# Window offsets of the counting loop: one packed word for two steps instead of one word for each

## The chip, the cores and the metric

The kernel runs on one core of one Trainium2 chip, as one program that computes four graph layers one after the other. The metric is the device time of one execution in microseconds (us). Beside it stands a profile: the trace of one execution, with what each engine did and when. The engines are PE (TensorE, matmuls), DVE (VectorE), ACT (ScalarE), POOL (GpSimd) and SP (SyncE, which here only issues transfers).

## What is computed

The input is a node table `x` (1875 nodes x 256), 60,000 edges (`src`, `dst`, sorted by `dst`) and two edge types (2 and 8 kinds). Cut to what matters, the reference is

```python
x = _layernorm(x + _L0_gnn_ref(x, ..., src, dst, edge_type_8), axis=-1)   # attention over edges, 8 relations
x = _layernorm(x + _L1_gnn_ref(x, src, dst, edge_type_2, ...), axis=-1)   # agg = segment_sum(msgs[src], dst), 2 relations
x = _layernorm(x + _L2_gnn_ref(x, edge_index, ...), axis=-1)              # twice: segment_sum(xp[src], dst) / count
x = _layernorm(x + _L3_gnn_ref(x, edge_index, ...), axis=-1)
```

The first layer needs, for every edge, a row of a table of transformed nodes (gathered by source and edge type), a softmax over the edges of each destination, and a weighted sum. The second and third layers sum messages over edges. They do not gather rows: the kernel first counts how many edges run from each source to each destination (one table for each of the two edge types), and later multiplies the messages by that table of counts.

## The kernel before

The table of counts is the tile `adjacency` (name `ADJ` in the code: 128 partitions, 2 types, 118 windows of 240 columns, 16-bit integers). It is built in a walk of 586 steps, here called the counting loop. A step takes 128 sorted edges that fall into one window of 16 destinations, and four engines share it:

- DVE makes two one-hot tiles for the step, one of the source's low part (`onehots`, L954, 128 columns) and one of type, destination in the window and source's high part (L955, 480 columns).
- PE multiplies the two (L1497): the product is the 128 x 480 block of counts of this step, in one of four PSUM banks.
- ACT copies the block to SBUF as 16-bit integers (L578).
- DVE adds the block into `adjacency` at the step's window (`add_step`, L961). The window differs from step to step and is known only at run time, so the column where the block goes is read from a register.

DVE works eight steps ahead with the one-hots: in the loop, step u does the add of step u and then the one-hots of step u + 8. The loop has 18 turns of 32 steps, and 10 steps are left after it. At the head of each turn DVE loads the columns of the turn's 32 steps from the table `OFF` into registers (the helper `offsets`, whose load instruction has the line L331), then copies the one-hot keys of the turn into a small tile (L974), and then runs the 32 steps. The ten last steps have a load of their own. `OFF` is made by one DVE instruction ahead of the loop (L949): the window's number of each step times 240, as 32-bit integers.

The same helper `offsets` loads words elsewhere: PE loads 20 words at a time for the score part ahead of the counting loop (L1452, from `adjacency`) and four at a time in the weighted sum behind it (L1543, from `arena`); SP loads eight at a time (L409).

Each add waits for two semaphores: `a_ev` (ACT has copied this step's block) and `a_add` (the add before it has ended).

While the counting loop runs, the rows for the first layer are gathered. POOL issues 469 gathers of 128 rows each (L508), 67 batches of seven, into three slots in turn. SP stores each finished batch to DRAM (L385). ACT takes four columns out of each finished batch (`collect`, L541); 49 of the 67 collects stand in ACT's program between its copies of the counting loop, at fixed steps, one about every 12 steps, and one behind the loop; a collect waits until its batch has landed, and ACT's later copies wait behind it. POOL may go on to a slot's next batch when the batch before it in that slot has been stored and collected. After the counting loop and the last collect, DVE waits for the stores (L988 to L990), and the softmax over the edges begins.

## Time and profile before

| | us |
|---|---|
| median of 3 runs (lowest, highest) | 1996.43 (1991.94, 2006.88) |
| the profiled execution, whole | 1987.23 |
| span of its trace, first to last instruction | 1985.5 |
| DVE busy, share of the span | 1130.0 (57%) |
| POOL busy, share of the span | 602.2 (30%) |
| PE busy, share of the span | 1455.1 (73%) |

The counting loop takes the stretch from 354 to 895 us of the span, the last gather ends at 899.6, and the softmax part begins at 906. Times in the trace are counted from the start of the span. A row of the view in order of time gives start, duration, engine, line and operation, what it writes and reads, and in brackets how long the engine had been idle before it and what ended that; "issue" there means that nothing which the profile shows was waited for. Register operations and the loads into registers run on an engine's sequencer (DVEq, PEldq, SPq) and don't count as busy time. DVE instructions overlap by some tens of nanoseconds, so a step is read from start to start.

### The profile page before, as it was taken

The numbers are of one execution on the slowest core, as the hardware profiler recorded it, in microseconds if no ns is written. First come the engines' busy times: TensorE is split into PE (matmuls) and PEld (weight loads), VectorE is DVE, ScalarE is ACT, GpSimd is POOL, SyncE is SP. The second block draws the span as 40 slices with busy tenths as digits, with TensorE's granted clock in tenths as the row PEclk, the third lists the DMA queues.
The fourth block names the chain that finished last, engine by engine and source line by source line (L and its number), as shares of the span: only waits on it lengthen the run. The fifth ranks groups of instructions, "written<-read, shape, count | busy, mean of one in ns | idle before, by whom it ended". The sixth has DMA issues, their size and how long they took to land.

```text
span 1985.5 us, 21737 instructions
## 1 busy us (share of the span) xinstructions
PE 1455.1 (73%) x5426; PEld 750.2 (38%) x5426; DVE 1130.0 (57%) x2924; ACT 770.8 (39%) x1160; POOL 602.2 (30%) x517
## 2 busy tenths in 40 slices
PE   5598997776546555552069999698998789889740
PEld 2354654211101111111057777454444444554530
DVE  5221222799868878776879988650441450440537
ACT  1024765576545555550010000136773337157012
POOL 0102777688888888870000000000000000000014
PEclk9798555755555555555569999798999889989875
DMA  5723666545545554552048888000000100000013
GB/s 210 68 106 137 199 196 217 172 129 170 171 158 174 166 175 156 174 171 91 0 176 289 278 267 264 1 0 23 1 1 1 32 1 1 1 1 1 12 50 72
DMA packets 98139, 223.93 MB, mean 113 GB/s; under 512 B 32984, under 2 KB 57476, under 8 KB 97540
## 3 DMA queue, kind: packets, MB, share of 16 engines
q1 hardware_dynamic: 74084, 158.00, 24.0%
q0 software_dynamic: 23968, 64.77, 12.1%
q8 instruction: 54, 0.88, 0.2%
q14 instruction: 33, 0.27, 0.0%
HBM read 140.09 MB, written 82.63 MB: 112 GB/s over the span
## 4 chain that ended last, share of the span: by engine, by line
PE 54%; POOL 19%; DVE 13%; issue 7%; DMA 2%; ACT 2%; SPq 1%; DVEq 0%; POOLq 0%; ACTq 0%
POOL arena L508 19%; PE bank L1610 15%; PE bank L1549 11%; PE bank L1427 5%; PE bank L1460 4%; PE bank L1446 3%; PE bank L1630 2%; DVE arena L1029 2%; PE bank L1682 2%; PE bank L1594 2%; PE bank L1679 1%; DVE adjacency L961 1%; PE bank L1578 1%; SPq L369 1%; PE bank L1487 1%
## 5 line engine op out<-in xcount | busy, mean ns | idle before, releaser
L508 POOL DMA_INDIRECT arena<-feat_table,arena x469 | 565.1, 1205 | 268.3 <-issue 141.1
L1497 PE MATMUL bank<-arena 128*128 128x480 f16 x586 | 315.7, 564 | 212.5 <-DVE arena L955 106.3
L516 POOL DMA_INDIRECT arena<-al_table,edge_ends x15 | 14.3, 957 | 1030.1 <-DMA al_table<-arena 1025.8
L578 ACT ACTIVATE arena<-bank 128x480 uint16<-128x480 f32 x586 | 298.3, 590 | 59.4 <-PE bank L1497 57.5
L1610 PE MATMUL bank<-arena 128*128 128x472 f16 x1440 | 294.9, 369 | 12.0 <-DVE arena L1179 8.1
L961 DVE TENSOR_TENSOR adjacency<-adjacency,arena 128x480 uint16 x586 | 232.3, 396 | 58.9 <-ACT arena L578 52.9
L1497 PEld LDWEIGHTS bank<-arena 128*128 128x128 f16 x586 | 60.7, 104 | 467.9 <-DVE arena L955 270.9
L1549 PE MATMUL bank<-arena 128*128 x966 | 228.2, 391 | 0.8 <-issue 0.3
L1610 PEld LDWEIGHTS bank<-arena 128*128 128x128 bf16 x1440 | 142.7, 99 | 164.0 <-issue 18.3
L955 DVE TENSOR_SCALAR arena<-iota,arena 128x480 f16<-128x480 f16 x586 | 197.5, 337 | 0.0
L1549 PEld LDWEIGHTS bank<-arena 128*128 128x128 f32 x966 | 174.6, 190 | 54.6 <-issue 33.3
L1088 DVE TENSOR_TENSOR arena<-arena 128x1024 f32<-128x1024 f32 x118 | 140.3, 1213 | 18.7 <-DMA arena<-edge_rows 18.4
L954 DVE TENSOR_SCALAR arena<-iota,arena 128x128 f16<-128x128 f16 x586 | 143.3, 244 | 0.0
L686 ACT ACTIVATE arena<-adjacency 128x1888 f16<-128x1888 uint16 x30 | 108.9, 3629 | 50.2 <-PE bank L1610 50.2
L1427 PE MATMUL bank<-arena 128*128 128x512 f32 x240 | 110.0, 613 | 22.9 <-ACT arena L530 19.8
L647 ACT ACTIVATE arena<-adjacency 128x1888 f16<-128x1888 uint16 x30 | 108.9, 3635 | 34.6 <-PE bank L1610 34.6
L608 ACT ACTIVATE ln_rstd<-ln_mean_var 128x15 f32<-128x15 f32 x3 | 0.6, 215 | 269.4 <-DVE ln_mean_var L1137 269.4
L1200 DVE COPY arena<-bank 128x472 f32<-128x472 f32 x12 | 7.0, 642 | 149.6 <-PE bank L1610 149.6
L530 ACT ACTIVATE arena<-bank 128x512 f32<-128x512 f32 x60 | 35.8, 597 | 142.8 <-PE bank L1427 114.2
L555 ACT ACTIVATE arena<-bank 128x512 f16<-128x512 f32 x128 | 67.3, 599 | 48.5 <-PE bank L1448 28.2
L541 ACT ACTIVATE arena<-arena 128x28 f32<-128x28 f32 x67 | 15.2, 226 | 182.5 <-DMA arena<-feat_table,arena 182.5
L1460 PE MATMUL bank<-arena 128*128 x588 | 75.1, 189 | 11.4 <-issue 10.4
(285 smaller groups left out, 1593.3 us busy)
## 6 DMA issues: line engine op xcount, KB each, us to landing
edge_rows<-arena SPq DMA_DIRECT2D x67, 910.0 KB, 4.1
arena<-edge_rows SPq DMA_DIRECT2D x117, 520.0 KB, 4.6
feat_table<-arena SPq DMA_DIRECT2D x60, 256.0 KB, 2.2
arena<-feat_table,arena POOLq DMA_INDIRECT x469
arena<-in_w SPq DMA_DIRECT2D x1, 2048.0 KB, 9.8
arena<-in_xT SPq DMA_DIRECT2D x1, 1920.0 KB, 18.4
arena<-in_x SPq DMA_DIRECT2D x1, 1792.0 KB
xt_table<-arena SPq DMA_DIRECT2D x3, 528.0 KB, 3.2
```

The source lines that it names most:

```text
L508: g.indirect_dma_start(out=SLOT[k][:, j, :], out_offset=None, in_=feat_t, in_offset=bass.IndirectOffsetOnAxis(ap=IE[:, GB * b + j:GB * b + ...
L578: a.activation(EV[st % AS].rearrange("p r k -> p (r k)"), PS[4 + st % 4][:, 0:R2 * KW], ACT.Copy)\
L647: a.activation(chunk(CH1, c % 2, wide), ADJ[:, r, :].rearrange("p (n s) -> p n s", s=SH)[:, :, sh], ACT.Copy).then_inc(s["chunk_ready"], 1)
L954: v.tensor_scalar(OHS[st % AS], iota128[:, :], lo, None, ALU.is_equal)
L955: v.tensor_scalar(OHK[st % AS], iota480[:, :], key, None, ALU.is_equal).then_inc(s["a_oh"], 1)
L961: v.tensor_tensor(dst, dst, EV[st % AS], ALU.add).then_inc(s["a_add"], 1)
L1088: v.tensor_tensor(rows, rows, al, ALU.mult).then_inc(s["r_wgt"], 1)
L1427: ins = mm(PS[c][:, :], XT0[:, k, P * t:P * (t + 1)], W0[:, k, 512 * c:512 * (c + 1)], start=(k == 0), stop=(k == 1))
L1460: ins = mm(PS[4 + g % 2][:, 3 * H * k:3 * H * (k + 1)], KO[g % 3][:, lo:lo + P], ERW[:, bass.ds(offs[k], 3 * H)], start=True, stop=True)
L1497: mm(PS[4 + st % 4][:, 0:R2 * KW], OHS[st % AS], OHK[st % AS], start=True, stop=True).then_inc(s["a_mm"], 1)
L1549: mm(BANKS[:, bass.ds(out_at, D)], OHR[:, (st // RG) % ORING, P * (st % RG):P * (st % RG + 1)], FBf[:, bass.ds(places[st % RK] >> 12, D)], ...
L1610: ins = mm(PS[4 * fo + j][:, 0:CW], m[:, P * fo:P * (fo + 1)], ch[:, CW * j:CW * (j + 1)], start=(c == 0 and q == 0), stop=(c == n - 1 and ...
```

## The change

The table of offsets holds one word for two steps: the column of the even step in the low 15 bits, that of the odd step in the bits above. A column is at most 240 x 117 = 28,080, which fits 15 bits. DVE makes the table with three instructions in place of one (a multiply in place over the windows' numbers, a shift of the odd ones, an or with the even ones), loads 16 words in place of 32 at the head of a turn (5 in place of 10 after the loop), and takes the two columns of a word apart with a register operation for each: an and for the even step, a shift for the odd one.

```diff
@@ -76,6 +76,8 @@
 RSTEPS = E // P + NT
 RB = 4
 RK, PACK = 4, 4096
+OPACK = 2 ** 15
+assert STEPS % 2 == 0 and AU % 2 == 0 and KW * WINS < OPACK
 RBLK = -(-TILES // RB)
 RRING = 32
 NRB = RRING // RB
@@ -231,7 +233,9 @@
         SELR = EARLY[:, SB0 + 4 * Q:SB0 + 4 * Q + GR * RSTEPS].rearrange("p (g s) -> p g s", g=GR)
 
         SLO, KEY, DJ, IDX, WS, IOT = (ar(o, STEPS) for o in (A_SLO, A_KEY, A_DJ, A_IDX, A_WS, A_IOT))
-        OFF = ar(A_WI, STEPS).bitcast(I32)
+        OFF = ar(A_WI, STEPS // 2).bitcast(I32)
+        WSI = ar(A_WS, STEPS).bitcast(I32)
+        WSI2 = WSI.rearrange("p (n k) -> p n k", k=2)
         SEL = ar(A_SEL, GR, STEPS)
         Fl = ar(A_F, 4, Q)
         DST = Fl[:, 2, :].rearrange("p (g e) -> p g e", g=GR)
@@ -946,8 +950,20 @@
                 if c >= 2:
                     dve.wait_ge(s["sc_mm"], c - 1)
                 v.tensor_scalar(SELT[0:n, c % 2, :], IOT[0:n, 0:Q], TCOL[0:n, c:c + 1], None, ALU.is_equal).then_inc(s["selt"], 1)
-            link(v.tensor_scalar(OFF, WS, float(KW), None, ALU.mult))
-
+            link(v.tensor_scalar(WSI, WS, float(KW), None, ALU.mult))
+            link(v.tensor_single_scalar(OFF, WSI2[:, :, 1], 15, ALU.logical_shift_left))
+            link(v.tensor_tensor(OFF, OFF, WSI2[:, :, 0], ALU.bitwise_or))
+
+
+            def pair_offsets(step, n):
+
+                low = KW * (WINS - 1)
+                pairs = offsets(DVE, step, n // 2, low * (OPACK + 1))
+                at = []
+                for pair in pairs:
+                    for half in (pair & (OPACK - 1), pair >> 15):
+                        at.append(nc.s_assert_within(half, 0, low, skip_runtime_bounds_check_because="a window's number times its width"))
+                return at
 
             def onehots(st, lo, key):
 
@@ -968,7 +984,7 @@
             for st in range(AS):
                 onehots(st, *step_cols(st))
             with dve.Fori(0, A_N) as i:
-                offs = offsets(DVE, i * AU, AU, KW * (WINS - 1))
+                offs = pair_offsets(i * (AU // 2), AU)
 
                 dve.wait_ge(s["a_oh"], i * AU + AS)
                 v.tensor_copy(SK, SLO_KEY[:, :, bass.ds(i * AU + AS, AU)]).then_inc(s["turn_cols"], 1)
@@ -976,7 +992,7 @@
                 for u in range(AU):
                     add_step(i, u, offs[u])
                     onehots(AS + u, SK[:, 0, u:u + 1], SK[:, 1, u:u + 1])
-            offs = offsets(DVE, A_N * AU, STEPS - A_N * AU, KW * (WINS - 1))
+            offs = pair_offsets(A_N * AU // 2, STEPS - A_N * AU)
             for st in range(A_N * AU, STEPS):
                 add_step(0, st, offs[st - A_N * AU])
                 if st + AS < STEPS:
```

The program of the other four engines is the same, instruction for instruction. What stands on DVE's queue is shown at three places; the names in the rows are tiles, "ISA" is an instruction that works on registers for the address of the next one, and REGISTER_ALU is one operation on registers.

The first place is the head of a turn of the loop, on DVE. Before:

```order
L970 ISA
L331 TENSOR_LOAD arena
L973 REGISTER_ALU
L974 ISA [waits a_oh]
L974 COPY arena<-arena 128x64
L975 REGISTER_ALU
L958 REGISTER_ALU [waits turn_cols]
L961 ISA [waits a_add,a_ev]
L961 TENSOR_TENSOR adjacency<-adjacency,arena 128x2x240
```

And with the change:

```order
L986 ISA
L335 TENSOR_LOAD arena
L989 ISA
L990 ISA [waits a_oh]
L990 COPY arena<-arena 128x64
L991 REGISTER_ALU
L974 REGISTER_ALU [waits turn_cols]
L977 REGISTER_ALU [waits a_add,a_ev]
L977 ISA
L977 TENSOR_TENSOR adjacency<-adjacency,arena 128x2x240
```

Between the load and the first add there is one register operation more (L977), one has become an ISA instruction (L989), and the wait for ACT's copy now stands on the new register operation.

The second place is the inside of a turn, on DVE: two steps, from the add of an odd step on. Before, each step reads alike:

```order
L954 TENSOR_SCALAR arena<-iota,arena 128x128
L955 TENSOR_SCALAR arena<-iota,arena 128x480
L958 REGISTER_ALU
L961 ISA [waits a_add,a_ev]
L961 TENSOR_TENSOR adjacency<-adjacency,arena 128x2x240
```

With the change, an odd step and the even step after it:

```order
L974 REGISTER_ALU
L977 ISA [waits a_add,a_ev]
L977 TENSOR_TENSOR adjacency<-adjacency,arena 128x2x240
L970 TENSOR_SCALAR arena<-iota,arena 128x128
L971 TENSOR_SCALAR arena<-iota,arena 128x480
L974 REGISTER_ALU
L977 REGISTER_ALU [waits a_add,a_ev]
L977 ISA
L977 TENSOR_TENSOR adjacency<-adjacency,arena 128x2x240
```

The odd step's shift has gone into the ISA instruction that it had before; the even step's and has become a row of its own, behind the waits and ahead of the add.

The third place is the end of the setup, on DVE, ahead of the first one-hots. Before:

```order
L948 TENSOR_SCALAR arena<-arena,step_tile 74x512 [waits sc_mm]
L949 TENSOR_SCALAR arena<-arena 128x586
L954 TENSOR_SCALAR arena<-iota,arena 128x128 [waits a_add,dve_link]
L955 TENSOR_SCALAR arena<-iota,arena 128x480
```

With the change:

```order
L952 TENSOR_SCALAR arena<-arena,step_tile 74x512 [waits sc_mm]
L953 TENSOR_SCALAR arena<-arena 128x586
L954 TENSOR_SCALAR arena<-arena 128x293 [waits dve_link]
L955 TENSOR_TENSOR arena<-arena 128x293 [waits dve_link]
L970 TENSOR_SCALAR arena<-iota,arena 128x128 [waits a_add,dve_link]
L971 TENSOR_SCALAR arena<-iota,arena 128x480
```

Two instructions of 293 columns stand between the multiply and the first one-hots.

## Rows read from the trace of the kernel before

**Rows 1.** The page's part 4: shares of the last chain by line.

```profile
POOL arena L508 19%; PE bank L1610 15%; PE bank L1549 11%; PE bank L1427 5%; PE bank L1460 4%; PE bank L1446 3%; PE bank L1630 2%; DVE arena L1029 2%; PE bank L1682 2%; PE bank L1594 2%; PE bank L1679 1%; DVE adjacency L961 1%; PE bank L1578 1%; SPq L369 1%; PE bank L1487 1%
```

**Rows 2.** Groups by line, POOL, 424 to 900 us: busy, mean | idle, releasers.

```profile
L508 POOL DMA_INDIRECT arena<-feat_table,arena x300 | 385.3, 1284 | 91.4 <-issue 90.8 <-ACT arena L541 0.6
```

**Rows 3.** The same view for DVE, in the same stretch.

```profile
L961 DVE TENSOR_TENSOR adjacency<-adjacency,arena 128x480 uint16 x512 | 202.8, 396 | 54.9 <-ACT arena L578 49.6 <-DVE arena L974 4.0 <-DVE adjacency L961 1.2
...
L974 DVE COPY arena<-arena 128x64 f32 x15 | 2.9, 197 | 33.1 <-issue 33.1
```

**Rows 4.** Waits, POOL, 340 to 910 us: total us, times, longest.

```profile
POOL arena L508 <- ACT arena L541: 9.4, 5, 5.6
```

**Rows 5.** Timeline, POOL: single gathers, with the first and last long one.

```profile
395.54 1.16 POOL L508 DMA_INDIRECT arena<-feat_table,arena  x1 [2.52 <-ACT arena L541]
...
407.30 7.46 POOL L508 DMA_INDIRECT arena<-feat_table,arena  x1 [0.30 <-issue]
...
432.05 8.94 POOL L508 DMA_INDIRECT arena<-feat_table,arena  x1 [0.30 <-ACT arena L541]
441.29 0.95 POOL L508 DMA_INDIRECT arena<-feat_table,arena  x1 [0.30 <-issue]
...
461.21 1.17 POOL L508 DMA_INDIRECT arena<-feat_table,arena  x1 [0.30 <-issue]
462.68 4.53 POOL L508 DMA_INDIRECT arena<-feat_table,arena  x1 [0.30 <-issue]
...
878.29 3.05 POOL L508 DMA_INDIRECT arena<-feat_table,arena  x1 [0.30 <-issue]
```

**Rows 6.** Timeline, DVE: the end of one turn and the head of the next.

```profile
438.62 0.40 DVE L961 TENSOR_TENSOR adjacency<-adjacency,arena 128x480 uint16 x1
...
439.35 0.40 DVE L961 TENSOR_TENSOR adjacency<-adjacency,arena 128x480 uint16 x1
...
439.83 0.33 DVE L955 TENSOR_SCALAR arena<-iota,arena 128x480 f16<-128x480 f16 x1
442.15 0.20 DVE L974 COPY arena<-arena 128x64 f32 x1 [1.99 <-issue]
442.64 0.41 DVE L961 TENSOR_TENSOR adjacency<-adjacency,arena 128x480 uint16 x1 [0.29 <-DVE arena L974]
```

**Rows 7.** Chain in order of time, 895 to 910 us, around the last gather.

```profile
898.65 2.90 DMA arena<-feat_table,arena
...
901.56 4.81 DMA edge_rows<-arena
```

**Rows 8.** Timeline, DVE: two of the last adds, and what follows them.

```profile
890.09 0.41 DVE L961 TENSOR_TENSOR adjacency<-adjacency,arena 128x480 uint16 x1 [0.20 <-DVE adjacency L961]
890.70 0.41 DVE L961 TENSOR_TENSOR adjacency<-adjacency,arena 128x480 uint16 x1 [0.20 <-DVE adjacency L961]
...
894.50 0.27 DVE L985 MEMSET arena<- 128x256 f32 x1
```

**Rows 9.** Loads into registers, L331 and L409: count, ns min/median/max, first and last start.

```profile
L331 PEldq TENSOR_LOAD <-arena x121: 329/333/782, 1016.6 to 1250.6; - x121
L331 PEldq TENSOR_LOAD <-adjacency x32: 1357/1374/2880, 189.1 to 330.5; - x32
L331 DVEq TENSOR_LOAD <-arena x19: 1601/2105/3761, 356.2 to 885.6; - x19
...
L409 SPq TENSOR_LOAD <-scores x14: 522/528/799, 1016.9 to 1226.7; - x14
```

**Rows 10.** Register operations, L958, L961 and L970, in the same form.

```profile
L958 DVEq ALU_OP  x558: 40/40/40, 359.1 to 884.8; - x186
...
L961 DVEq FUSED_REGOPS  x586: 46/46/52, 362.2 to 893.9; - x196
...
L970 DVEq FUSED_REGOPS  x18: 85/85/85, 356.0 to 856.0; - x18
```

**Rows 11.** Timeline, DVE: the setup's last part, the first add, and a later instruction.

```profile
354.49 0.46 DVE L949 TENSOR_SCALAR arena<-arena 128x586 int32<-128x586 f32 x1
...
362.31 0.41 DVE L961 TENSOR_TENSOR adjacency<-adjacency,arena 128x480 uint16 x1 [3.26 <-ACT arena L578]
...
907.80 0.69 DVE L996 TENSOR_TENSOR arena<-arena 128x508 f32<-128x508 f32 x1
```

## The prediction

> **What bounds the kernel now.** I read the chain that ended last first. Its largest line is POOL's gathers, 19% of the span, while DVE's add, the instruction that uses the offsets, holds 1% [rows 1]. Both belong to the stretch from 354 to 900 us, so the question is which of the two ends that stretch. The groups by line of 424 to 900 us answer it. POOL's gathers are busy for 385.3 us and idle for 91.4, of which 90.8 is its own issue (0.30 between two gathers) and 0.6 is a wait for ACT [rows 2]: POOL does nothing but gather there. DVE's add was preceded by 54.9 us of idle time, 49.6 of them until ACT had copied a block, and the copy at the head of a turn by 33.1 us of "issue" [rows 3]. DVE waits, POOL doesn't. DVE waits for ACT because ACT stands in a collect, and the collect waits for a gather to land.
>
> The end says the same. The last add is over before 894.50, while the last gather starts at 898.65, lands 2.90 us later and is stored until 906.37 (901.56 + 4.81), and only then does the softmax begin [rows 7, 8]. In the whole stretch from 340 us on POOL waited for ACT 9.4 us in five places [rows 4], the last one above 1 us at 395.54 [rows 5]. Up to there DVE's steps hold POOL back through ACT's collects; from there POOL runs on its own.
>
> The timelines show one more thing. A gather takes 0.95 us where DVE stands still and 1.17 where it works, and fourteen gathers, from the one at 407.30 to the one at 878.29, take over 2 us, 82.1 us in sum [rows 5]. The one at 432.05 takes 8.94 and ends at 440.99; DVE's last instruction of the turn ended at 440.16 (439.83 + 0.33) [rows 5, 6]. So POOL froze and came free 0.83 us after DVE stopped. All fourteen are alike, but for the last but one: each ends 0.82 or 0.83 us after the end of a DVE instruction behind which DVE paused, six of them at the head of a turn, the others where DVE waited for ACT. After DVE restarts (442.64, rows 6) the next freeze begins some 16 to 20 us later (462.68, rows 5).
>
> **What the change removes.** At a turn's head DVE's engine is idle for 1.99 us ahead of the copy and for 0.29 ahead of the add [rows 6]; from the last add of the old turn to the first of the new one it is 442.64 - 439.35 = 3.29 us, where a step takes 439.35 - 438.62 = 0.73: 2.56 us extra. The load of 32 words is 2.105 us of it [rows 9]. No load of 16 words is in the trace. PE loads 4 words in 0.333 us and 20 in 1.374, SP 8 in 0.528, DVE 32 in 2.105 and, in its shortest load, that of the ten last steps, 10 in 1.601 [rows 9]. From 4 to 20 words a word costs (1.374 - 0.333)/16 = 0.065 us, from 20 to 32 (2.105 - 1.374)/12 = 0.061; by these 16 words take 1.374 - 4 x 0.065 = 1.11. From 10 to 32 on DVE alone a word costs 0.023, and 16 words take 1.74. Below 0.528, SP's eight words, it can't be. I take 1.1, since four sizes lie on that line and one doesn't: 1.0 us less per turn, with the ends 0.37 and 1.58.
>
> **What it adds at the head of a turn.** One register operation, and one that becomes an ISA instruction. The operation itself is 0.040, the longest ISA form here 0.085 [rows 10]; between two of the last adds, where only register work and semaphores stand, the idle time is 0.20 [rows 8], so one operation with its issue is between 0.04 and 0.20. I take 0.1 (two or three such things fit into the 0.20), and 0.05 for the other (0.085 - 0.040). A turn's head gets shorter by 1.0 - 0.15 = 0.85 us (ends: 0.37 - 0.25 = 0.12 and 1.58 - 0.09 = 1.49). There are 17 heads inside the loop: 14.5 us of DVE's time (2 to 25). The first load lies under the first one-hots, and the add behind it waits 3.26 us for ACT anyway [rows 11].
>
> **What it adds to a step.** The even step's and stands between its wait and its add. Where no one-hots lie between, two adds follow each other at 890.70 - 890.09 = 0.61 us [rows 8], and that is all that the semaphore, the register work and the add itself need; in the loop a step takes 0.73 because the engine also runs the one-hots. So 0.12 us of register work per step is covered, and 0.1 costs nothing. At 0.20, 0.08 in each of 288 even steps would show: 23 us of DVE's time, which lies under the 54.9 us that DVE waits [rows 3]. The shift inside the odd step's ISA instruction can add 0.04 (0.085 against 0.046, rows 10) and is covered too.
>
> **What it adds ahead of the loop.** Two instructions of 293 columns: below the 0.46 of the multiply over 586 columns and the 0.69 of a two-input instruction over 508 [rows 11], with their semaphores at most 1.3 us. They push the first one-hots back, but the first add waits 3.26 us for ACT, whose first block waits for PE. Hidden; uncovered it would be 1.3 us, once.
>
> **The sum.** DVE gets 14.5 us faster, and the question is what the end makes of it. Up to 395.54 it counts: one head of a turn lies ahead of POOL's last real wait, so POOL starts 0.85 us earlier. After that POOL sets the end, and what DVE saves turns into waiting: it reaches the next collect 0.85 us earlier, POOL has had 0.85 us less of DVE's pause, and so the wait for ACT is 0.85 us longer. DVE's busy time, in which gathers take 1.17 us or freeze, is the same, and the freezes are set by how long DVE runs on without a pause, which is 32 steps as before. The 15 heads of 33.1 us [rows 3] give up 12.8 us, and the 54.9 grow to about 68. The time falls by 0.85, rounded to 1: 1987.2 - 1 = 1986.2 for the profiled execution. The median of the runs is 9.2 us above that execution, so the sum stands at 1995 beside the 1996.4.
>
> The Trainium skill, page "SBUF — State Buffer", section "Who interferes with whom", says that DVE and GpSimd share one pair of ports, held for a whole instruction, and that the later of the two blocks fully. By that rule POOL would gather only in DVE's pauses, and each microsecond taken from a pause is one that DVE has to wait again elsewhere: no gain, and a loss where a pause gets too short. The frozen gathers (8.94 us, free 0.83 after DVE's end) agree; those of 1.17 us beside a working DVE do not block fully.
>
> **The rivals.**
>
> *The gain arrives.* If POOL isn't the bound but only looks so, because each freeze ends when DVE pauses, and DVE pauses sooner, then all 17 heads count: 1995 - 13.7 = 1981 (at the load's short end 1971). For it: six of the fourteen freezes do end at a head. Against it: between two heads lie the same 32 steps, and a freeze begins some 16 to 20 us into them, so it lasts as long as before.
>
> *The pause gets too short (slower).* A frozen gather comes free and ends 0.83 us into a pause; the pause ahead of the copy shrinks from 1.99 to about 1.04 us (1.99 - 1.0 + 0.05). Should the load take less than 0.9 us, the pause would be under 0.83 us, and the six freezes that end at a head might go on into the next turn. A freeze costs 82.1/14 - 0.95 = 4.9 us on the average; six more of them are 29 us: 2025. Against it: 16 words would have to load at much less than 0.06 us each, and POOL probably needs only the beginning of a pause. The Trainium skill's rule above, taken strictly, speaks for this one.
>
> *The load doesn't get shorter.* If a load costs by something else than its words, the heads get 0.15 us longer, 2.6 us in all, under DVE's waits: 1996. Against it stand the four sizes in rows 9.
>
> **Chances.** The giveback, 1995: 70%, with its own range of 1987 to 2003, since the freezes' places can shift by one or two of 4.9 us either way. The gain arrives, 1981: 18%. The load stays, 1996: 6%. The pause too short, 2025: 6%. The range from 1980 to 2006 holds the first (nearly 64 of its 70), the third (5) and about 11 of the second's 18. A difference under 1% (20 us) can hardly be told from none for this kernel, whose three runs lie 15 us apart. Faster by over 1% (below 1976.5) takes the second rival at its far end: 4%. Slower by over 1% (above 2016) is the pause too short, in most of its cases: 5%. Within 1%: 91%.
>
> **What would show it.** The loads of the loop near 1.1 us in place of 2.1, and the idle time ahead of the copy near 1.0. The step at 0.73 as before. POOL's idle time with almost no wait for ACT after 400 us, and DVE's wait for ACT's copy grown from 55 to about 68 us. The last gather near 899, within some 8 us. The prediction is wrong if DVE's waits for ACT stay at 55 us and the last gather moves ahead by the 14 us, or if freezes run on past the head of a turn.

## The result, and the profile after

| | before | after |
|---|---|---|
| median of 10 runs (lowest, highest), us | 1994.71 (1984.18, 2006.88) | 1929.85 (1925.43, 1935.82) |
| ratio to before, 95% interval | | 0.9669 (0.9644 to 0.9695) |
| profiled execution, us | 1987.23 | 1927.66 |
| span of its trace, us | 1985.5 | 1925.9 |

The kernel became 3.3% faster: 65 us, where 1 us was forecast; DVE's shorter heads of turns had been put at 14.5 us in all, most of it given back as waiting. In the changed kernel the lines have moved: POOL's gather is L512 (before L508), the add L977 (L961), the copy at a turn's head L990 (L974), ACT's copy L582 (L578), its collect L545 (L541), the load L335 (L331).

First the small things, which came as forecast. The loads and the register operations of DVE's sequencer, after (count, ns min/median/max, first and last start):

```profile
L335 DVEq TENSOR_LOAD <-arena x19: 993/1102/2623, 356.6 to 826.4; - x19
...
L977 DVEq FUSED_REGOPS  x586: 46/72/113, 361.8 to 834.9; - x196
L977 DVEq ALU_OP  x293: 40/45/50, 361.7 to 834.3; - x147
```

A load takes 1.10 us instead of 2.105 [rows 9], and every second step has one more operation of 0.045 us. The timeline of DVE, after, over one turn's end and the next head:

```profile
412.53 0.39 DVE L977 TENSOR_TENSOR adjacency<-adjacency,arena 128x480 uint16 x1
...
413.01 0.33 DVE L971 TENSOR_SCALAR arena<-iota,arena 128x480 f16<-128x480 f16 x1
414.38 0.19 DVE L990 COPY arena<-arena 128x64 f32 x1 [1.05 <-issue]
414.94 0.41 DVE L977 TENSOR_TENSOR adjacency<-adjacency,arena 128x480 uint16 x1 [0.36 <-DVE arena L990]
```

From the last add to the first of the next turn it is 2.41 us; it was 3.29 [rows 6]. So this head gives 0.88 us.

Now the large thing. The gathers of POOL, after, in the view by line, and below them the groups by line of 424 to 840 us, POOL and then DVE (busy, mean | idle before, by releaser):

```profile
L512 POOL DMA_INDIRECT arena<-feat_table,arena x469: 941/1157/1586, 184.9 to 839.7; - x157
```

```profile
L512 POOL DMA_INDIRECT arena<-feat_table,arena x295 | 327.9, 1112 | 89.9 <-issue 86.2 <-ACT arena L545 3.7
```

```profile
L977 DVE TENSOR_TENSOR adjacency<-adjacency,arena 128x480 uint16 x510 | 202.5, 397 | 11.0 <-DVE arena L990 5.1 <-ACT arena L582 4.4 <-DVE adjacency L977 1.6
...
L990 DVE COPY arena<-arena 128x64 f32 x15 | 3.4, 226 | 19.5 <-issue 19.5
```

The longest gather takes 1.59 us. Not one of the fourteen that took up to 8.94 us [rows 5] is left, and a gather takes 1112 ns on the average instead of 1284 [rows 2]. DVE waits for ACT's copy 4.4 us instead of 49.6 [rows 3]. On the page, before and after in this order, POOL's busy time falls by 58.4 us:

```profile
L508 POOL DMA_INDIRECT arena<-feat_table,arena x469 | 565.1, 1205 | 268.3 <-issue 141.1
```

```profile
L512 POOL DMA_INDIRECT arena<-feat_table,arena x469 | 506.7, 1080 | 268.6 <-issue 137.4
```

That is the gain. Fourteen gathers of 82.1 us in sum would at 1.17 each be 16.4, so 65.7 us of standstill are gone; some 7 come back, because DVE pauses less, at its heads (19.5 us of "issue" instead of 33.1) and above all for ACT (4.4 instead of 49.6), so that more gathers lie beside a working DVE. Before, the last gather started at 898.65 [rows 7]; after, it starts at 839.7, 58.9 us earlier, and the span is 59.6 us shorter. The end of the loop is now nearly even between the engines (timeline of DVE, after; the wait is for the last batch's store):

```profile
835.09 0.41 DVE L977 TENSOR_TENSOR adjacency<-adjacency,arena 128x480 uint16 x1 [0.26 <-DVE adjacency L977]
835.62 0.27 DVE L1001 MEMSET arena<- 128x256 f32 x1
847.58 0.06 DVE L1006 MEMSET cnt<- 128x1 f32 x1 [11.69 <-DMA edge_rows<-arena]
```

Below, a gather over 2 us is called a freeze. The question is why they vanished.

### The profile page after: what moved, and what is told of

It reads as the page before. It is cut to its first block, busy times and chain, and to the rows that moved or that the text cites. A ratio compares the mean times of both kernels' runs of the same rounds, so it can differ in the third digit from the quotient of the medians.

```text
span 1925.9 us, 22032 instructions
## 1 busy us (share of the span) xinstructions
PE 1469.7 (76%) x5426; PEld 749.3 (39%) x5426; DVE 1132.1 (59%) x2926; ACT 796.1 (41%) x1160; POOL 543.9 (28%) x517
## 4 chain that ended last, share of the span: by engine, by line
PE 56%; DVE 18%; issue 11%; POOL 7%; DMA 2%; ACT 2%; SPq 1%; DVEq 1%; POOLq 0%; ACTq 0%
PE bank L1626 15%; PE bank L1565 12%; POOL arena L512 7%; PE bank L1443 5%; PE bank L1476 4%; PE bank L1462 3%; DVE arena L970 3%; PE bank L1646 2%; DVE arena L971 2%; DVE arena L1045 2%; PE bank L1698 2%; DVE adjacency L977 2%; PE bank L1610 2%; PE bank L1695 1%; PE bank L1684 1%
## 5 line engine op out<-in xcount | busy, mean ns | idle before, releaser
L512 POOL DMA_INDIRECT arena<-feat_table,arena x469 | 506.7, 1080 | 268.6 <-issue 137.4
L1513 PE MATMUL bank<-arena 128*128 128x480 f16 x586 | 332.0, 572 | 137.0 <-DVE arena L971 118.1
L582 ACT ACTIVATE arena<-bank 128x480 uint16<-128x480 f32 x586 | 324.0, 577 | 113.7 <-PE bank L1513 110.6
L977 DVE TENSOR_TENSOR adjacency<-adjacency,arena 128x480 uint16 x586 | 232.5, 397 | 14.8 <-ACT arena L582 7.1
L970 DVE TENSOR_SCALAR arena<-iota,arena 128x128 f16<-128x128 f16 x586 | 142.0, 242 | 0.0
L1111 DVE TENSOR_TENSOR arena<-iota,arena 128x1024 f32<-128x1024 f16 (+1 forms) x61 | 73.7, 1210 | 13.0 <-PE bank L1565 12.8
```

The source lines that it names most:

```text
L512: g.indirect_dma_start(out=SLOT[k][:, j, :], out_offset=None, in_=feat_t, in_offset=bass.IndirectOffsetOnAxis(ap=IE[:, GB * b + j:GB * b + ...
L582: a.activation(EV[st % AS].rearrange("p r k -> p (r k)"), PS[4 + st % 4][:, 0:R2 * KW], ACT.Copy)\
L970: v.tensor_scalar(OHS[st % AS], iota128[:, :], lo, None, ALU.is_equal)
L977: v.tensor_tensor(dst, dst, EV[st % AS], ALU.add).then_inc(s["a_add"], 1)
L1513: mm(PS[4 + st % 4][:, 0:R2 * KW], OHS[st % AS], OHK[st % AS], start=True, stop=True).then_inc(s["a_mm"], 1)
```

## The experiments

"Before" in a call is the unchanged kernel measured beside the runs. Its median differs from call to call (1998.1, 1991.4, 1984.6, 1968.1 us), so each kernel goes by its ratio to its own. The runs are called e1 to e16, as in their labels. Freezes are counted in the one profiled execution of each kernel; how many the others had no trace shows. Of each edit the lines that matter are shown, and `...` stands for text left out.

### The two halves of the change apart

Two runs take one half each. The short load without unpacking: the odd step uses its pair's word plus 240, so its counts go to wrong windows.

```diff
-                for half in (pair & (OPACK - 1), pair >> 15):
-                    at.append(...)
+                at += [pair, pair + KW]
```

> The short load alone: 16 words are loaded at the head of a turn as in the change, but no step takes a word apart. The even step uses the word as it is, the odd step the next window (word + 240, a constant that folds into the address), so the blocks of the odd steps are added at a wrong window and the counts are wrong; the work per step is that of the kernel before. Theory A (a gap inside the turn): the gatherers' freezes went away because the register work that the change puts behind the even step's wait uses up the step's cover, so that once in a turn, near its eighth step, DVE's engine runs dry for 0.03 us and lets POOL through. Then the short load alone keeps the step's cover, the step's gaps stay away, a dozen gathers of over 2 us stay, and the time is 1990 us (1980 to 2000), as my prediction's giveback had it. Theory B (the shorter pause): it is the pause of 1.05 us in place of 1.99 at the head, by which POOL and DVE meet in another phase. Then no gather is over 2 us and the time is near 1927.

Measured: 1964.0 us, ratio 0.985 (0.979 to 0.991). Six freezes are left, where theory A had a dozen and theory B none, and the time lies between theirs. The longest freeze takes 9.67 us:

```profile
L512 POOL DMA_INDIRECT arena<-feat_table,arena x469: 942/1104/9674, 188.6 to 870.5; - x157
```

The unpacking without the short load: 32 words as before, those of odd steps shifted by 15 in the table and back in the register.

```diff
+                words = offsets(DVE, step, n, low * OPACK)
+                for e, o in zip(words[0::2], words[1::2]):
+                    for half in (e & (OPACK - 1), o >> 15):
```

> The register work alone: 32 words are loaded as in the kernel before, the odd steps' words stand shifted by 15 bits in the table, and each step takes its word apart as in the change (an and behind the even step's wait, a shift in the odd step's address instruction). Theory A (a gap inside the turn): steps longer than 0.74 us near the eighth step of a turn as with the change, no or few gathers over 2 us, and DVE's steps set the end; the heads of the turns are as long as before, 0.87 us longer than with the change, so 1930 + 17 x 0.87 = 1945 us (1938 to 1955). Theory B (the shorter pause): the pause of 1.99 us is back, so the freezes are, and the time is 1995 or a little more.

Measured: 1943.4 us, ratio 0.973 (0.967 to 0.979); loads of 2.105 us as before, and no freeze. Theory A had 1945 and theory B 1995, so the shorter pause isn't needed:

```profile
L513 POOL DMA_INDIRECT arena<-feat_table,arena x469 | 505.2, 1077 | 277.5 <-issue 134.4
...
L513 POOL DMA_INDIRECT arena<-feat_table,arena x469: 942/1156/1432, 191.5 to 848.3; - x157
```

The larger part is the part that was to cost nothing: the register operations. A counter-test keeps them all and moves them out of the way: each half is computed one step early, behind the previous add, so nothing but the wait stands ahead of an add.

```diff
                     add_step(i, u, offs[u])
+                    if u + 1 < AU:
+                        v.compute_val(offs[u + 1])
```

> The change with the register work moved off the add's path: each step's half is taken out of its word (and or shift) right behind the add of the step before, ahead of that step's one-hots, while DVE's sequencer would otherwise wait. Loads and pauses are those of the change. Theory A (a gap inside the turn): the step has its cover back, DVE runs through a turn without a gap, the freezes are back, and the time is 1990 us (1975 to 2000). Theory B (the shorter pause): no freezes, 1927 us.

Measured: 1967.6 us, ratio 0.987 (0.981 to 0.993), with six freezes up to 8.94 us; the time is that of the short load alone, and neither 1990 nor 1927. So the operations act by where they stand: between the wait and the add.

### A gap in DVE's stream?

Why there? In the trace of the changed kernel every turn has a stretched step, u = 7, by 0.03 us, and most have a second right behind it, by 0.2 to 0.26. Theory A was that this short standstill lets POOL out of the freeze. Only the first is DVE's own: its add is released late by its register work. In the second DVE's one-hot takes 0.53 us instead of 0.33, beside the end of a gather that went first, as the fifth turn shows (timeline, POOL and then DVE):

```profile
470.70 1.17 POOL L512 DMA_INDIRECT arena<-feat_table,arena  x1 [0.30 <-issue]
472.17 0.95 POOL L512 DMA_INDIRECT arena<-feat_table,arena  x1 [0.30 <-issue]
```

```profile
470.64 0.40 DVE L977 TENSOR_TENSOR adjacency<-adjacency,arena 128x480 uint16 x1
...
471.86 0.33 DVE L971 TENSOR_SCALAR arena<-iota,arena 128x480 f16<-128x480 f16 x1
472.15 0.46 DVE L977 TENSOR_TENSOR adjacency<-adjacency,arena 128x480 uint16 x1
...
472.69 0.53 DVE L971 TENSOR_SCALAR arena<-iota,arena 128x480 f16<-128x480 f16 x1
```

The gather that starts 0.06 us behind an add waits (1.17); the one that starts 0.02 behind doesn't (0.95), and then the one-hot at its end takes 0.2 more.

Three runs put waits that are long satisfied into the kernel before, to make a gap by hand.

```diff
+                    if u == 8:
+                        for _ in range(3):
+                            dve.wait_ge(s["consts"], 1)
                     add_step(i, u, offs[u])
```

> The kernel before with one gap made by hand: ahead of the add of the ninth step of each turn, DVE's sequencer runs three more waits on a semaphore that has long been set (0.07 us each by the distance of such a wait to the next register operation, 0.2 in all, of which the step covers 0.12). Nothing else is changed. Theory A (a gap inside the turn): a gap of some 0.08 us once a turn is enough; few or no gathers over 2 us, and the time is that of the kernel before with the freezes gone and DVE in command: 1945 us (1938 to 1955). Theory B (the shorter pause): 1995 us, the freezes as before.

Measured: 1990.5 us, ratio 0.997 (0.993 to 1.001), 12 freezes. No step at u = 8 got longer: the waits lay beside the running add. With ten of them:

> The kernel before with ten waits, all long satisfied, ahead of the add of the ninth step (u = 8) of every turn: the three of the earlier run were too few to show as a gap. Offsets, load and head are those of before. Theory A (a freeze needs some 20 steps without a gap in VectorE's stream, so that one short gap in the turn ends them): a step of about 0.9 to 1.1 us stands at u = 8 of every turn, 0 to 2 gathers over 2 us instead of 14, and about 1945 us where before is 1996. Theory B (the freezes go with the length of the pause at the turn's head): 12 to 14 gathers over 2 us as before, and 1995 to 2002 us.

Measured: 1988.4 us, ratio 1.001 (0.997 to 1.006), 12 freezes, and again no step got longer. With six, written behind the wait for the add before:

```diff
                 dve.wait_ge(s["a_add"], i * AU + (st + 1))
+                if st == 8:
+                    for _ in range(6):
+                        dve.wait_ge(s["consts"], 1)
```

> The kernel before with six satisfied waits at u = 8 of every turn, now between the wait for the add before and the add itself, where nothing covers them: in the earlier run the ten waits stood ahead of that wait and lay beside the running add, so that no gap came of them. The step should be 0.85 to 1.1 us long at u = 8. Theory A (a gap in the middle of the turn ends the long gathers): 0 to 2 gathers over 2 us, and 1940 to 1950 us where before is 1992 to 1998. Theory C (it is the register work in every second step, which leaves less slack between VectorE's instructions, gap or no gap): 10 to 14 gathers over 2 us remain and the time is 1988 to 2002 us.

Measured: 1986.6 us beside 1984.6, but its four runs lie between 1950.4 and 1993.6, so the time says nothing; 13 freezes. The program runs these waits ahead of that for the add, so they were hidden once more; what moved is a stretched step of 0.2 us at u = 30, again a one-hot of some 0.53 us, and many freezes end beside it. All three say nothing on theory A at u = 8. Put into the kernel with early halves, ahead of the add of u = 8, ten waits did make a gap (u = 7 longer by 0.14 us; in most turns u = 9, too, by 0.19):

> The change with both halves of a word computed behind the add before (the run that had 6 freezes and 1967 us), and the same ten satisfied waits ahead of the add of u = 8. Theory A: the gap is back and does what the register work behind the wait did: 0 to 1 gathers over 2 us and 1927 to 1937 us. Theory B (it mattered that the register work stands in every second step): about 6 gathers over 2 us, 1967 to 1972 us.

Measured: 1929.9 us, ratio 0.970 (0.963 to 0.976), with one freeze of 2.32 us, where 1967.6 stood without the gap. That was as theory A says, and two runs with other lengths of turn were to check it.

```diff
-AU = 32
+AU = 16
```

> The kernel before, unpacked, with turns of 16 steps instead of 32 on all engines: 36 loads of 16 words (1.10 us each) instead of 18 of 32 (2.1 us), so the heads together take about 14 us more of VectorE's time (17 more heads of 1.6 us, less 17 us of load). Theory A: no stretch of VectorE's stream reaches 20 steps without a gap, so 0 or 1 gathers over 2 us; the 50 us of the freezes less 14 us of heads: about 1955 to 1965 us. Theory B (freezes go with the head's length and number, not with the stretch between): some 6 remain, and with the 14 us the time is 1978 to 1995 us.

Measured, for the unpacked kernel with turns of 16: 1939.9 us, ratio 0.976 (0.970 to 0.982), no freeze, though the loads together are no shorter. The count is theory A's; the time is 15 us below its range. In no trace with turns of 32 did a freeze begin before u = 17; here DVE stands still after every 16 steps.

> The change with turns of 64 steps: 9 loads of 32 words in place of 18 of 16, half as many heads. If the stream is gapless for over 20 steps at some place of each turn (theory A, and one hiccup in a turn as now), the freezes come back: 6 to 14 gathers over 2 us and 1955 to 1985 us. If the odd steps' register work is what ends them wherever it stands (theory B), none comes back and VectorE saves about 5 us of heads: 1922 to 1927 us.

Measured, for the changed kernel with turns of 64: 1929.2 us, ratio 0.970 (0.964 to 0.976), and no freeze. Theory A had 6 to 14 here: between u = 9 and u = 47 there are 38 steps with no stretched one. Its rival hit the mechanism. The saving of 5 us didn't come; a head now waits 5.3 us, though its load takes 2.1 (waits of DVE in this kernel: total us, times, longest):

```profile
DVE arena L990 <- issue: 42.6, 8, 6.2
```

At the first of these heads most of the rest lies ahead of the load, between the branch at a turn's end and the first operation of the next (DVE's sequencer, 408 to 414 us; the last two numbers are the start):

```profile
L986 DVEq COMPARE_BRANCH  x1: 68/68/68, 409.0 to 409.0; - x1
L986 DVEq FUSED_REGOPS  x1: 85/85/85, 412.5 to 412.5; - x1
```

In the kernel before, these two stand 0.3 us apart (439.4 and 439.7). What DVE's sequencer does in the 3.4 us no view shows.

### The register operation itself

A pair of runs separates the gap from the operations. The first takes early only the halves of steps 6 to 10, which removes the stretched step; the second takes early all but those.

```diff
+                    if 6 <= u + 1 <= 10:
+                        v.compute_val(offs[u + 1])
```

```diff
+                    if u + 1 < AU and not 6 <= u + 1 <= 10:
+                        v.compute_val(offs[u + 1])
```

> The change, with the halves of steps 6 to 10 alone computed a step early, so that the stretched step at u = 7 should go; in all other steps the register work stands behind the wait, as in the change. Theory A: no gap in the turn, so about 6 gathers over 2 us and 1960 to 1970 us, as with all halves early. Theory C: no gather over 2 us and 1924 to 1930 us.

Measured: 1927.7 us, ratio 0.975 (0.965 to 0.985). No stretched step at u = 7 or 8, and no freeze:

```profile
L512 POOL DMA_INDIRECT arena<-feat_table,arena x469: 940/1162/1549, 183.5 to 842.1; - x157
L977 DVEq ALU_OP  x239: 40/45/50, 362.7 to 836.7; - x120
```

> The other half of the pair: all halves a step early but those of steps 6 to 10, so that the stretched step at u = 7 should stay and the rest of the turn has its slack back. Theory A: 0 to 1 gathers over 2 us, 1925 to 1935 us. Theory C: about 6 gathers over 2 us, 1960 to 1970 us.

Measured: 1947.2 us, ratio 0.982 (0.969 to 0.996); three of the four runs took 1947 to 1948 us and one 1928.5. The profiled one, of 1947.1, has 7 freezes, which begin at u = 17 to 23 and end at u = 26, each in a one-hot of 0.54 us. The stretched step that was to stay at u = 7 is not there, so this run doesn't test theory A, and its time lies between the two theories. The first run of the pair decides: with no stretched step at u = 7 or 8 there is no freeze, so the gap isn't needed in the changed kernel. But e6 shows that a gap there goes nearly as far with the operations moved away, and in the changed kernel both are present.

Then the operation alone, in the kernel before: 32 plain words, and in every second step an "and" that leaves the offset as it is.

```diff
+                for u in range(AU):
+                    if u % 2 == 0:
+                        offs[u] = nc.s_assert_within(offs[u] & 32767, 0, low, ...)
```

> The kernel before, its 32 words unpacked, with one register operation that changes nothing (offset and 32767) in every second step, between the wait for the add before and the add. Nothing else of the change is in it. Theory C (that operation alone takes the long gathers away): 0 gathers over 2 us and 1938 to 1948 us, as the unpacking with unshortened loads gave 1943.4. If it needs the packed words' shift in the other steps too: 6 or more long gathers, 1960 us and over.

Measured: 1939.9 us, ratio 0.987 (0.982 to 0.992), no freeze, though here, too, each turn has a stretched step, u = 27. With `u % 2 == 0 and u < 16`, in the first half of each turn alone:

> The same operation in the even steps of the first half of each turn alone (u = 0 to 14). If it acts only at its own steps (C, local): the long gathers, which begin at u = 17 to 28, stay: 10 to 14 of them, 1985 to 2000 us. If it starts a count of some 20 steps anew (C, count): from u = 14 to the turn's end are 17 steps, so 0 to 2 long gathers, 1938 to 1950 us.

Measured: 1958.1 us, ratio 0.996 (0.992 to 1.000): nine freezes, 43.7 us, all begun at u = 19 or later: the "local" case in kind, though the time is 27 us under its range, in a call whose before took 1968.1. The timeline of POOL there, second turn (a gather's row: start, us, [idle before]):

```profile
400.84 1.17 POOL L508 DMA_INDIRECT arena<-feat_table,arena  x1 [0.30 <-issue]
402.32 1.16 POOL L508 DMA_INDIRECT arena<-feat_table,arena  x1 [0.30 <-issue]
403.79 8.21 POOL L508 DMA_INDIRECT arena<-feat_table,arena  x1 [0.30 <-issue]
412.30 0.95 POOL L508 DMA_INDIRECT arena<-feat_table,arena  x1 [0.30 <-issue]
```

With `u % 2 == 0 and u >= 16`, in the second half alone:

> The same operation in the even steps of the second half of each turn alone (u = 16 to 30). If it acts at its own steps (C, local), no gather over 2 us begins, since they began at u = 17 to 28: 0 to 1, and 1938 to 1948 us. If a stretch of 16 steps without it is what loads a freeze that then breaks out, 6 or more remain and 1965 us or over.

Measured: 1934.8 us, ratio 0.984 (0.979 to 0.989), and no freeze, as the "local" case had it. Its register operations are these, eight in a turn, and its gathers:

```profile
L961 DVEq ALU_OP  x144: 45/45/50, 373.3 to 835.9; - x144
...
L508 POOL DMA_INDIRECT arena<-feat_table,arena x469: 940/1162/1444, 183.0 to 842.5; - x157
```

In this kernel no step from u = 2 on is stretched in any turn behind the first, and still POOL runs through to the turn's end. The timeline of POOL over its third turn, fourteen gathers in a row of which five stand here:

```profile
472.08 1.16 POOL L508 DMA_INDIRECT arena<-feat_table,arena  x1 [0.30 <-issue]
473.54 1.17 POOL L508 DMA_INDIRECT arena<-feat_table,arena  x1 [0.31 <-issue]
...
488.25 1.17 POOL L508 DMA_INDIRECT arena<-feat_table,arena  x1 [0.30 <-issue]
489.72 1.16 POOL L508 DMA_INDIRECT arena<-feat_table,arena  x1 [0.30 <-issue]
491.19 1.17 POOL L508 DMA_INDIRECT arena<-feat_table,arena  x1 [0.30 <-issue]
492.67 0.95 POOL L508 DMA_INDIRECT arena<-feat_table,arena  x1 [0.30 <-issue]
```

So one register operation of 0.045 us in every second step keeps POOL's gathers from freezing, at its own steps and not for the steps after it. What it does to an add can be read from the trace: the time from the end of the add's last register operation to the add's start, that is, how long it lies ready before DVE takes it up. Medians over the steps inside a turn, worked out from the rows of DVE's sequencer:

```
kernel                                        even steps  odd steps   freezes
before                                          188 ns      188 ns      14
short load, no unpacking (e1)                   188         170          6
halves early (e4)                               189         189          6
"and" in the first half (e14): u < 16           111         189          0 begun there
                               u >= 16          188         188          9 begun there
after                                           111         131          0
unpacking, long load (e2)                       115         135          0
"and" in all even steps (e13)                   112         188          0
"and" in the second half (e15): u >= 16         114         190          0
```

Where every second add comes 0.08 us later, no freeze begins; where all come early, they do, here at u = 19 to 28. Of the kernels not listed, those with all or most adds early (e3, e5, e9, e11: 0.16 to 0.19 us) have 7 to 13.

The Trainium skill, page "SBUF — State Buffer", section "Who interferes with whom", says that the order of issue decides which of DVE and GpSimd blocks. For a single gather these runs agree: starting 0.02 us behind an add it held up the one-hot, starting 0.06 behind it was held up itself. What makes a freeze is not the place of its start, however. In the kernel before, the gather of 462.68 that froze started 0.05 us behind an add, and the one ahead of it, which took 1.17 us [rows 5], 0.04 behind (timeline of DVE, before):

```profile
461.17 0.39 DVE L961 TENSOR_TENSOR adjacency<-adjacency,arena 128x480 uint16 x1
...
462.63 0.39 DVE L961 TENSOR_TENSOR adjacency<-adjacency,arena 128x480 uint16 x1
```

All fourteen started 0.05 to 0.06 us behind one, so a drift of the gathers against DVE's steps is no answer. And the strict reading that the prediction weighed, by which POOL gathers only in DVE's pauses, doesn't hold for this kernel: fourteen gathers in a row went through at 1.16 to 1.17 us beside a DVE that never paused.

### Two tries for a faster kernel

The change with turns of 16, whose loads are of eight words:

> The change with turns of 16 steps: 36 loads of 8 words (0.53 us, a row of the kernel before) where the unpacked kernel with turns of 16 had 36 of 16 words (1.10 us) and 1939.9 us. With no long gather in either, the load should count in full where VectorE sets the end: 36 x 0.57 = 20 us less, 1920 us. If GpSimd sets the end there instead, 1930 to 1940 us.

Measured: 1933.8 us, ratio 0.979 (0.969 to 0.989). A load takes 0.60 us, 0.07 more than SP's eight words [rows 9], a head fell by 0.35 us, 12.6 in 36, and the steps between the heads took some 5 us of that back, the stretched ones behind u = 7 above all; of the 20 us 6 arrived, across two calls. The time lies in the range for a GpSimd that sets the end, but not for that reason: the last add starts at 849.5 us, after the last gather, at 840.8.

```profile
L335 DVEq TENSOR_LOAD <-arena x37: 595/599/1884, 356.4 to 842.4; - x37
```

The change with turns of 64 and a gap in every eighth step:

```diff
+                for u in range(4, AU, 8):
+                    for m in (32764, 32766, 32760):
+                        offs[u] = nc.s_assert_within(offs[u] & m, 0, low, ...)
```

> The change with turns of 64 steps (1929.2 us, VectorE waiting about 4 us at each head, GpSimd setting the pace at 1.47 us a gather) and three more register operations that change nothing in every eighth step, for a gap of about 0.1 us in VectorE's stream that lets a gather through at 0.95 instead of 1.17 us and costs VectorE 0.26 us. With 72 such gaps GpSimd gains up to 72 x 0.22 = 16 us and VectorE loses up to 72 x 0.36 = 26 us, of which its waits at the heads cover about 25: 1917 to 1927 us if GpSimd's pace sets the end, 1930 to 1940 us if the gaps cost more than the heads hold.

Measured: 1959.3 us, ratio 0.995 (0.992 to 0.998): slower than either case of the expectation. POOL did gain (489.1 us busy, 510.1 in e8), and DVE paid for it: the heads did not shrink, they grew (POOL's gathers on the page, then DVE's waits):

```profile
L512 POOL DMA_INDIRECT arena<-feat_table,arena x469 | 489.1, 1043 | 307.8 <-issue 135.3
```

```profile
DVE arena L994 <- issue: 54.8, 8, 8.1
```

The 4 us at a head of 64 steps, which I had taken for waiting that could be spent, are no wait for POOL or ACT: "issue" is all that the profile shows for them, and most of it lies behind the branch (e8). No version ran measurably faster than the change; without its stretched step it took 1927.7.

## Why the prediction was wrong

- **The load of 16 words, 1.1 us:** 1.102. Right; the line through four sizes held. The load behind the loop stays off it, as it was: 0.99 us for 5 words, 1.60 for 10 before [rows 9].
- **0.85 us for a head:** 0.88. Right.
- **The step stays at 0.73, the register work is covered:** for DVE it was. The operation cost 0.08 of the 0.19 us for which an add lay ready, and DVE's step stayed at 0.735 but for the stretched steps, some 0.29 us in most turns, 0.2 of it beside a gather that went first. Nothing to pay, as the prediction had it; but that cover was not empty, as POOL's fate hung on it.
- **The setup hidden:** the first add's register work starts at 361.8 us; it was 362.2 [rows 10]. Right.
- **POOL sets the end and gives DVE's savings back as waiting:** it failed, and with it the forecast. The step was "the freezes are set by how long DVE runs on without a pause, which is 32 steps as before". The run of 32 steps is the same in the kernels with the operation (e13, e15), and the freezes are gone. A long run of steps is needed for one (none with turns of 16), but it isn't enough: in these runs freezes stand only where the adds also lie ready early. DVE's waits for ACT, which were to grow to 68 us, fell to 4.4 for the copy, and the last gather, which was to stay near 899, moved to 839.7. I had costed each edit by the time it takes on its own engine, and called the freezes a given of the kernel. A gain of over 1% had stood at 4%, and for another reason.
- **The rivals:** the gain of DVE's heads alone would have been 1981, and the slower one had the freezes run on past a pause that got too short. The pause became 1.05 us, POOL came free in it (e1, e4), and neither had the freezes vanish. The Trainium skill's rule of full blocking, page "SBUF — State Buffer", section "Who interferes with whom", as the prediction read it, pointed to no gain or a loss; that way the time did not go.

What is shown: the register operation between wait and add, by itself, removes every freeze where it stands in the even steps of the whole turn (e13; e2 with the odd steps' shifts) or of its second half (e15), and not where it stands in the first half alone (e14); the stretched step isn't needed for that (e10, e15), and moving the operation out of that place brings six back (e4). With it moved away, a gap early in the turn took five of the six away again (e6). What the two halves of the change are worth differs with what else is there. The operations alone gave 1.3 to 2.7% (e13, e15, e2). The short load without operations in that place gave 1.3 and 1.5% (e4, e1), more than its 14.5 us, since the freezes fell to six. With no freezes, kernels with the long load took 1934.8 to 1943.4 us and those with the short one 1927.7 to 1929.9: 5 to 16 us, across calls.

What stays open: whether it is the later issue of the add or something else about a register operation there, since no run delayed an add by other means in every second step; so why the freezes vanish is argued from the table, and only that the operation does it is shown. Why no freeze begins before u = 17, and why the short load alone takes eight of fourteen away, no run tells. Nor was it followed up why the kernel before differs by 30 us between calls; the last two calls ran on other chips than the first two.

## What to carry to other kernels

If an engine stands frozen for microseconds beside another engine's gapless stream, treat the freeze as something that a small shift in issue can end, not as a fixed cost: a cheap register operation at the place of issue is worth a run. When an edit is costed at nothing because slack covers it, ask who lived on that slack, on other engines too. And test an edit's parts apart: here the part that was meant to save gave less than the part that was meant to cost (e1, e2).

## What the runs showed of the hardware that was not expected

- A gather beside a working DVE takes 1.16 to 1.17 us and the next starts 1.47 us after it, which is two of DVE's steps (2 x 0.735); beside an idle DVE it takes 0.95.
- Which of the two is held up turns on some 0.04 us: gathers that start 0.02 us behind an add take 0.95 and DVE's one-hot 0.53; those that start 0.06 behind take 1.17 and the one-hot 0.33.
- In these runs freezes began only where nearly every add lay ready some 0.16 to 0.19 us before DVE took it up, and not before the 18th step of a turn; where every second add had 0.12 or less, none began.
- Satisfied waits ahead of the wait for a running add cost nothing, ten of them included (e5, no step longer), and waits written behind it were run ahead of it (e9).
- A load of DVE takes 0.60 us for 8 words, 1.10 for 16, 2.105 for 32: some 0.06 us a word. Behind the loop it took 0.99 for 5.
- A turn of 64 steps idles 5.3 us at its head with a load of 2.1, a turn of 32 only 1.99 with the same load [rows 6]; the difference lies behind the branch.
